# Second attention: the value sums of a step divided in two by queries, one half behind each pair of transposed scores

## The edit

`values(s)` becomes `values(s, half)`. Half 0 takes queries 0 to 255, half 1 takes queries 256 to 511. Half 0 of step s - 2 stays where the values were, behind scores(1); half 1 comes behind scores(3). Only half 1 counts `pv_ready`. The accumulation flag that starts a sum is set in half 0 of a group's first step alone. The copy of the finished sums to U moves from kt = 1 before the exponential of g = 2 to kt = 2 before the exponential of g = 0.

```diff
             def exps(s):
                 for g in range(G4):
-                    if s % 16 == 1 and g == 2 and s > 16:
+                    if s % 16 == 2 and g == 0 and s > 16:
 
                         act.wait_ge(sem.pv_ready, 16 * (s // 16))
                         act.activation(U[:, :], bank(6), ACT.Copy).then_inc(sem.u_copied, 1)
...
-            def values(s):
+            def values(s, half):
 
                 hg, kt = s // 16 % 4, s % 16
-                if kt == 0:
+                if kt == 0 and half == 0:
                     if due(s // 16):
                         pe.wait_ge(sem.u_copied, s // 16)
+                queries = slice(256 * half, 256 * half + 256)
                 for g in range(G4):
-                    pe.wait_ge(sem.exp_done, 4 * s + g + 1)
+                    if half == 0:
+                        pe.wait_ge(sem.exp_done, 4 * s + g + 1)
                     col = (4 * hg + g) * VW
-                    last = pe.matmul(ps[32 * g:32 * g + VW, 6, :], V[:, kt, col:col + VW],
-                                     probs[:, 4 * (s % 4) + g, :], start=(kt == 0), stop=(kt == 15))
-                last.then_inc(sem.pv_ready, 1)
+                    last = pe.matmul(ps[32 * g:32 * g + VW, 6, queries], V[:, kt, col:col + VW],
+                                     probs[:, 4 * (s % 4) + g, queries], start=(kt == 0 and half == 0),
+                                     stop=(kt == 15 and half == 1), skip_group_check=True)
+                if half:
+                    last.then_inc(sem.pv_ready, 1)
...
                 scores(1)
                 if s > 1:
-                    values(s - 2)
+                    values(s - 2, 0)
                 scores(2)
                 if s < 256 - LEAD:
                     nat(s + LEAD, 0)
                 scores(3)
+                if s > 1:
+                    values(s - 2, 1)
                 if kt == turn_kt and s > 16:
                     turn_outputs(s // 16)
...
-            values(254)
-            values(255)
+            for s in (254, 255):
+                for half in range(2):
+                    values(s, half)
             turn_outputs(16)
```

## What the kernel has to compute

```python
qkv = (einsum('bnd,ed->bne', x, qkv_w) + qkv_b).reshape(b, n, 16, 24)
q, k, v = split(qkv, 3, axis=-1)          # n = 2048 tokens, 16 heads, 8 dims each
attn = softmax(einsum('bhqd,bhkd->bhqk', q, k) * 8 ** -0.5, axis=-1)
out = einsum('bhqk,bhkd->bhqd', attn, v)
out = einsum('bnd,ed->bne', out, fc_w) + fc_b + x
```

## Baseline

| | us |
|---|---|
| median of 3 runs | 1359.95 (1357.17 to 1360.05) |
| the profiled execution | 1353.36 |
| its span, first to last instruction | 1351.5 |
| DVE busy, ACT busy, PE busy | 875.6, 794.4, 1167.3 |
| the 1024 exponentials of the second attention | 347.3 to 1059 in the span |
| mean granted TensorE clock | 0.945 |

### One profiled run, no edit

The page is one execution under the profiler, slowest core; times in us unless marked ns, Lnnn a source line. Parts: engine busy times, 40 slices in busy tenths (PEclk is TensorE's granted clock), DMA queues, the critical chain, the costliest instruction groups (busy, mean ns, idle before and its releaser), DMA issues.

```text
span 1351.5 us, 17475 instructions
## 1 busy us (share of the span) xinstructions
PE 1167.3 (86%) x6846; PEld 604.4 (45%) x6846; DVE 875.6 (65%) x1244; ACT 794.4 (59%) x1423; POOL 18.0 (1%) x25
## 2 busy tenths in 40 slices
PE   4765999887888888888888888888888789999998
PEld 4533788523333333333323233323321258787877
DVE  4767333489799999999999999999920332212222
ACT  2435434342477777777777777777775553344342
POOL 0001000000000000000000000000000000000000
PEclk9896999889599999999999999999985889999999
DMA  9000000000000000000000000000000000000000
GB/s 364 1 0 0 1 0 0 1 0 0 1 2 1 1 2 1 1 1 1 2 1 2 1 1 1 1 2 1 1 1 1 0 0 1 9 1 8 0 8 8
DMA packets 5414, 14.56 MB, mean 11 GB/s; under 512 B 352, under 2 KB 4576, under 8 KB 4832
## 3 DMA queue, kind: packets, MB, share of 16 engines
q1 hardware_dynamic: 5056, 10.84, 2.1%
q10 hardware_dynamic: 288, 2.76, 0.5%
HBM read 12.29 MB, written 1.05 MB: 10 GB/s over the span
## 4 chain that ended last, share of the span: by engine, by line
PE 67%; DVE 17%; ACT 13%; issue 2%; DMA 1%; SPq 0%; DVEq 0%; ACTq 0%
PE ps L797 18%; PE ps L811 15%; DVE mx L1194 9%; ACT probs L491 9%; PE ps L914 9%; PE ps L677 5%; PE ps L679 4%; PE ps L678 4%; ACT eh L537 2%; PE ps L768 2%; PE ps L714 1%; PE ps L895 1%; PE ps L743 1%; DMA x<-x_in 1%; DVE Qs L1182 1%
## 5 line engine op out<-in xcount | busy, mean ns | idle before, releaser
L491 ACT ACTIVATE probs<-ps 128x512 f32<-128x512 f32 x1024 | 533.4, 601 | 193.2 <-PE ps L811 193.1
L1194 DVE TENSOR_REDUCE mx<-ps 128x2 f32<-128x1024 f32 x512 | 605.5, 1220 | 56.1 <-PE ps L768 55.5
L811 PE MATMUL ps<-Qb,Ks 32*128 32x512 f32 x1024 | 329.0, 494 | 71.5 <-ACT probs L491 71.5
L811 PEld LDWEIGHTS ps<-Qb,Ks 32*128 32x128 f32 x1024 | 127.5, 189 | 382.5 <-ACT probs L491 356.1
L797 PE MATMUL ps<-probs,V 128*16 128x512 f32 x2048 | 284.3, 629 | 0.0
L768 PE MATMUL ps<-Ks,Qb 32*128 32x512 f32 x1024 | 238.9, 506 | 17.7 <-DVE mx L1194 12.6
L537 ACT ACTIVATE eh<-ps,MW 128x512 f32<-128x512 f32 x128 | 88.0, 688 | 95.3 <-PE ps L679 94.5
L768 PEld LDWEIGHTS ps<-Ks,Qb 32*128 32x128 f32 x1024 | 96.2, 186 | 77.2 <-DVE mx L1194 44.8
L1331 DVE SCALAR_TENSOR_TENSOR acc<-ps,gate,acc 128x128 f32<-128x128 f32 x128 | 36.0, 344 | 129.3 <-PE ps L914 128.9
L914 PEld LDWEIGHTS ps<-MW,eh 128*128 128x128 f32 x1024 | 118.3, 192 | 2.6
L914 PE MATMUL ps<-MW,eh 128*128 128x128 f32 x1024 | 119.2, 275 | 0.0
(11 more groups left out here) (214 smaller groups left out, 1014.0 us busy)
## 6 DMA issues: line engine op xcount, KB each, us to landing
MW<-moe_in SPq DMA_DIRECT2D x1, 4454.0 KB, 24.3
FW<-ffn_in SPq DMA_DIRECT2D x1, 2824.5 KB, 12.4
SW<-spectral_in ACTq DMA_DIRECT2D x1, 1479.5 KB, 9.6
DW<-mods_in ACTq DMA_DIRECT2D x1, 1219.0 KB, 6.2
x<-x_in SPq DMA_DIRECT2D x4, 256.0 KB, 10.8
out<-x SPq DMA_DIRECT2D x4, 256.0 KB, 2.3
AW<-attn_in SPq DMA_DIRECT2D x1, 836.5 KB, 14.0
Qb<-mT SPq DMA_DIRECT2D x32, 8.0 KB
```

Of the source, the lines that this page charges most:

```text
L491: act.activation(probs[:, 4 * (s % 4) + g, :], score(n), ACT.Exp, scale=SCALE1) \
L811: pe.matmul(score(n), Ks[rows, hg, kt * P:kt * P + P], Qb[rows, hg, :], start=True, stop=True).then_inc(sem.st_ready, 1)
L1194: dve.tensor_reduce(mx[:, k // 16 % 2, k % 16 // 4, k % 4, 2 * pair:2 * pair + 2], ps[:, at:at + 2, :], AX, ALU.max).then_inc(sem.bank_rea ...
```

## Timing with the edit

Change in run time: -6.9%.

| | before | after |
|---|---|---|
| median of the runs, us | 1360.0 | 1266.8 |
| profiled execution, us | 1353.36 | 1266.21 |
| span, us | 1351.5 | 1264.4 |

The ratio of the times is 0.931, with a 95% interval of 0.927 to 0.935. The forecast was 1286 with a range of 1259 to 1318, and the rival in which the last steps keep their clock was put at 1268. Some executions show a lower granted clock and take some per cent longer, whatever the kernel; the ratios here leave them out, the medians don't.

The account below looks back on a forecast made before the run. A loop through PE and ACT, 2.59 us a step, was taken to bound the kernel. Profiled 1353.4 less 64 (steps with pairs) and 9.5 (outside them) gave 1280; the median lies 6.6 above, so 1286, range 1259 to 1318.

Parts of the forecast that it names:

- the rival in which the last steps keep their clock: Steps 236 to 255, without pairs: TensorE stays at full clock, 12 x (3.64 - 2.15) = 18 us, 1268; chance 0.20.
- The loop that bounded: Second attention before the change: a loop through PE and ACT, 0.43 + 0.98 + 1.18 = 2.59 us, the whole period.
- The cost of a half: Value matmuls with half the columns on PE: 0.22 + 0.32 = 0.54 us, against 0.98 for the whole.
- The rival of costly switches: Each switch of the PE array costs more than 0.10: a half takes 0.74, 51 us more, 1337; chance 0.15.
- the one of the fixed cost: Half the values costs PE as much as the whole: 2.82 a step, 57 us slower, 1417; chance 0.05.
- the fourth: Half the values costs near 0.865, or DVE and ACT fall into a new rhythm of 2.59; chance 0.02.
- The next bound: Steps with pairs after the change: DVE's two maxima set 2.26 us a step, 230 steps, 520 us.
- the forecast sum of 555.5: Steps with pairs: 520 + 14 (negatives) + 10 (copied rows) + 10 (division) + 1.5 (copy to U), against 620 us.
- a clock that falls while pairs still run: Sign that the prediction is wrong: TensorE's clock drops within the 230 steps with pairs; no size given.
- The loop through ACT: Step after the change: scores, exponential and half the values in a loop, 1.18 + 0.43 + 0.54 = 2.15 us.
- 12 of the steps at half clock: Among steps 236 to 255, without pairs: half-clock steps go from 4.03 to 3.64 us, 0.39 less each.
- The copy to U: Once a group on ACT: delays the new group's values on PE by 0.55; 0.1 taken, 14 times, 1.5 us.

## Afterwards

### Why the prediction was right, and where it was not

- **The loop that bounded.** Right. Both halves in the old place give 2.60 and the old time; the whole behind S3 gives 2.65; the uneven division gives 1.18 + 0.43 + 0.77 to the hundredth.
- **The cost of a half.** 0.54 forecast, 0.55 measured. The way back of 0.10 is paid for each part, the columns are shared out. The rival of costly switches and the one of the fixed cost are out. So is the fourth, in which the step does not get shorter.
- **The next bound.** DVE at 2.26 for two maxima: right, without gaps. The maxima from 366.5 to 986.4 took 620 us; here is the same row after, with one more of them in it:

```profile
L1201 DVE TENSOR_REDUCE mx<-ps x461: 1210/1215/1226, 365.2 to 924.8; 128x2 f32<-128x1024 f32 x154
```

  559.6 less one interval of 1.13 is 558.5, against the forecast sum of 555.5. The 3 between are: the reduction into the negatives waits for the maximum ahead of it, so the interval of 1.13 grew to 2.17, by 1.04 and not by 0.93, but 14 of them lie in the row where the sum had 15 (+0.6); the division with the copy to U 0.69 a group and not 0.71 + 0.1 (-2); 459 intervals and not 460 (-1); and two falls of the clock of 6.8 us each, after kt = 12 of groups 1 and 8, which lengthen the group from 38.6 to 41.2 (+5) and which no term foresaw. The prediction had named a clock that falls while pairs still run as a sign of being wrong: it came, for 13.7 of 559 us, and cost 5. ACT idles 0.16 a step where about 0.3 was said, as PE and ACT run the plain steps at 2.22 and not at DVE's 2.26 and wait at kt = 12.
- **The loop through ACT.** 2.15 forecast, 2.22 measured. The term missed is ACT's wait instruction for pv_ready, 0.06. In the earlier trace rows it could not be seen, since that loop ran through S2, whose exponential has no such wait. In the changed kernel it costs 1.3 us, in the last 20 steps alone: from the last maximum to the last exponential of g = 0 it takes 45.4 with the negatives on POOL, and 44.1 with the wait moved as well.
- **The last 20 steps.** Here the forecast took the wrong branch. It let the clock fall as before and came to 1286; the clock stayed, as the rival said (1268, given 0.20). The step that failed is "12 of the steps at half clock": it carried the clock of the old steps over to steps that do the same work in 2.15 for 2.59. No row could settle it, and the forecast should have been less sure of it. Measured, PE is busy 45.53 of 46.00 us in this stretch, the clock is 1.00, and the stretch is 25 us shorter, where the forecast had 8 (3.5 and 12 x 0.39). The experiments with the last steps as before and with both halves in the old place show that the clock hangs on the order within these steps, and that pace and clock together are worth 25 to 28 us.
- **The sum.** By terms, the steps with pairs were forecast to save 64 and saved 61.5; the last 20 steps 8, by the rival 26, and saved 25.2; the first steps 1.6, and saved 5.1, since the clock came back sooner there, which was not foreseen. So the rival's 91 or 92 are met by 91.8 with errors of about 3 each way; that these cancel is luck. The 6.6 added for the distance of the median from the profiled execution belonged to the one profile before, whose first layer was 5 us shorter than in the profile after; for the changed kernel the distance is 0.6.
- **The copy to U.** 0.1 a group was allowed; none shows, and with the negatives on POOL the earlier copy saved none. PE waits 0.47 for it at kt = 2, and DVE's maxima go on behind each other:

```profile
396.30 0.62 PE L799 MATMUL ps<-probs,V 128*16 128x256 f32 x8 [0.47 <-ACT U L485]
396.31 2.35 DVE L1201 TENSOR_REDUCE mx<-ps 128x2 f32<-128x1024 f32 x2
```

- **The switches.** The way back from the values costs 0.10 beyond the columns, and on the way in no cost shows: V starts 0.43 behind a score. The rule of the Trainium skill on switches ("TensorEngine Tiling (Array Packing)", "Key Properties"), that changing the tiling mode drains TensorE, agrees with the trace on the way back.

### What to carry to other kernels

When an engine that runs in program order stands in a loop with others, look for the one long instruction group that stands in front of work whose inputs are ready, and ask whether it can be cut in two and put into two places that each have slack: cutting alone and moving alone gave nothing here, both together 62 us in the steps with pairs. Then work out which loop or engine is next, with each wait instruction counted, and stop cutting there. Small work on the new bound is worth moving only if no wait stands beneath it: of two such moves one gave 9 us by itself and 15 to 17 with the clock that stayed up, and one nothing.

### What was not expected of the hardware

- **The clock falls behind a wait.** In the changed kernel TensorE's clock is at 1.2 GHz for 6.8 us twice in the steps with pairs, each time behind the step at kt = 12, in which PE waits for DVE and then goes on with transposes:

```profile
420.82 0.50 PE L768 MATMUL ps<-Ks,Qb 32*128 32x512 f32 x2 [0.70 <-DVE mx L1201]
...
422.04 0.60 PE L777 MATMUL ps<-CW,m 128*8 128x128 f32 x4 [0.16 <-DVE mx L1201]
...
423.08 0.80 PE L768 MATMUL ps<-Ks,Qb 32*128 32x512 f32 x2
```

  The pair at 423.08 lasts 0.80 in place of 0.50. This happened in 2 of 14 groups here and in 3 in the kernel with the last steps as before; with the negatives on POOL that step, between two exponentials of g = 0, is 3.30 long and not 3.98, and the clock fell in no group. Each fall costs 2.6 us. One gap in PE's work is not enough to explain it: the kernel before has one as long in the same step of each group, in front of the transposes, and its clock stayed at 1.00 from 366.8 to 1001.7 us:

```profile
731.42 0.60 PE L777 MATMUL ps<-CW,m 128*8 128x128 f32 x4 [0.71 <-DVE mx L1194]
```

  Its step at kt = 12 is 3.4 long. The cause stays open.
- **A wait that is already fulfilled** costs ACT 0.06 where it stands between a result and its use (2.22 a step and 2.16 without it); ahead of the exponential of g = 3, where it was moved to, no cost shows.
- **Twice the matmuls for the same columns** cost PE 0.01 in 0.98 here, with four side by side in both.
